# Second convolution of a graph layer: own products of the first two groups first; last feed-forward turn stored by row blocks

**Profiler page.** One profiled execution on the slowest core, in us unless ns is written; L12 is line 12 of the kernel. 1 busy time (PEld: TensorE's weight loads), 2 busy tenths in 40 slices (PEclk: granted clock), 3 DMA queues, 4 the chain that ended last, 5 costly groups with the idle time before them and its releaser, 6 DMA issues.

```text
span 3115.8 us, 76806 instructions
## 1 busy us (share of the span) xinstructions
PE 3010.6 (97%) x23436; PEld 2905.3 (93%) x23437; DVE 2341.6 (75%) x7803; ACT 1940.2 (62%) x3933; POOL 2052.9 (66%) x2341
## 2 busy tenths in 40 slices
PE   2999999999998999999999998999999999999998
PEld 2999999999998999999999988898999999989997
DVE  7888888888875999999999987876555555555543
ACT  2988888888884666666666655444544445445443
POOL 5666666666645565656666555777777777777873
PEclk9999999999999999999999999999999999999999
DMA  5777777777766888888888873211222112222220
GB/s 136 189 194 191 194 195 194 195 194 194 192 175 176 239 238 235 241 235 241 232 240 237 238 215 89 51 42 41 48 42 46 41 40 47 43 45 51 45 50 22
DMA packets 471653, 448.14 MB, mean 144 GB/s; under 512 B 172093, under 2 KB 426780, under 8 KB 471574
## 3 DMA queue, kind: packets, MB, share of 16 engines
q1 hardware_dynamic: 341574, 259.34, 29.9%
q0 software_dynamic: 127600, 184.74, 24.8%
q10 hardware_dynamic: 2400, 3.15, 0.3%
HBM read 316.97 MB, written 130.37 MB: 144 GB/s over the span
## 4 chain that ended last, share of the span: by engine, by line
PE 76%; POOL 11%; issue 8%; DVE 2%; DMA 1%; ACT 1%; SPq 1%; POOLq 0%; DVEq 0%; ACTq 0%
PE ps L1514 15%; PE ps L1516 15%; PE ps L1515 15%; PE ps L1528 14%; PE ps L1521 6%; POOL sb_HB L422 4%; PE ps L1668 3%; PE ps L1669 3%; PE ps L1670 3%; POOL sb_SG L422 2%; POOL result L504 2%; POOL rest_rows L511 2%; PE ps L1543 2%; POOL sb_pool_scrap L386 0%; POOL sb_G L422 0%
## 5 line engine op out<-in xcount | busy, mean ns | idle before, releaser
L422 POOL DMA_INDIRECT sb_G<-hidden,sb_idx x500 | 522.8, 1046 | 215.8 <-issue 174.8
L422 POOL DMA_INDIRECT sb_G<-in_x,sb_idx x500 | 523.3, 1047 | 175.4 <-issue 175.1
L714 DVE TENSOR_TENSOR sb_U<-ps,sb_U 128x500 fp32r<-128x500 f32 x800 | 501.7, 670 | 179.9 <-ACT sb_U L1282 179.0
L1282 ACT ACTIVATE sb_U<-ps 128x500 fp32r<-128x500 f32 x800 | 436.3, 587 | 264.3 <-PE ps L1528 200.9
L1528 PE MATMUL ps<-sb_S,sb_G 128*128 128x100 f32 x4000 | 483.2, 277 | 36.2 <-ACT sb_G L1301 21.6
L1528 PEld LDWEIGHTS ps<-sb_S,sb_G 128*128 128x128 f32 x4000 | 470.6, 195 | 37.8 <-issue 20.1
L1161 DVE TENSOR_TENSOR sb_U<-sb_GL,sb_U 128x500 fp32r<-128x500 f32 x408 | 277.5, 682 | 268.6 <-ACT sb_U L1447 266.1
L1514 PE MATMUL ps<-sb_f_hi,sb_U 128*125 128x256 f32 x1632 | 464.5, 285 | 8.0 <-DVE sb_U L1161 7.7
L1515 PE MATMUL ps<-sb_f_lo,sb_U 128*125 128x256 f32 x1632 | 460.0, 282 | 0.0
L1516 PE MATMUL ps<-sb_f_hi,sb_U 128*125 128x256 f32 x1632 | 459.3, 281 | 0.0
L1446 ACT ACTIVATE sb_GL<-ps,sb_fb_col 128x500 f32<-128x500 f32 x408 | 277.4, 680 | 230.8 <-PE ps L1670 185.4
(11 more groups left out here) (303 smaller groups left out, 8719.1 us busy)
## 6 DMA issues: line engine op xcount, KB each, us to landing
sb_X<-in_x SPq DMA_DIRECT2D x200, 448.0 KB
hidden<-sb_O SPq DMA_DIRECT2D x100, 448.0 KB
sb_X<-hidden SPq DMA_DIRECT2D x100, 448.0 KB
result<-sb_O SPq DMA_DIRECT2D x100, 448.0 KB
sb_X<-in_x SPq DMA_DIRECT2D x200, 52.0 KB
sb_edge_tab<-edge_records SPq DMA_DIRECT2D x500, 2.0 KB
sb_G<-in_x,sb_idx POOLq DMA_INDIRECT x500
sb_G<-hidden,sb_idx POOLq DMA_INDIRECT x500
```

What stands on the lines that cost most here:

```text
L422: gp.indirect_dma_start(out=out_t[:, j], out_offset=None, in_=table, in_offset=bass.IndirectOffsetOnAxis(ap=offsets[:, j:j + 1], axis=0), ...
L714: v.tensor_tensor(lo[:, s, d, :], banks[bank][:, 0:GN], hi[:, s, d, :].bitcast(fp32), ALU.subtract).then_inc(e["lo"], 1)
L1282: s_.activation((XTH if own else ATH)[:, s, d, :], banks[bank][:, 0:GN], ACT.Copy).then_inc(e["hi"], 1)
```

**Timings so far.**

| what | value |
|---|---|
| time, median of 3 runs | 3121.41 us (3117.27 to 3121.88) |
| time of the profiled execution | 3117.58 us |
| span of the profiled execution | 3115.8 us |
| granted TensorE clock over the span | 0.991 |
| TensorE matmuls busy | 3010.6 us, 97% |
| VectorE, ScalarE, GpSimd busy | 2341.6, 1940.2, 2052.9 us |

**Task.**

```python
# x: 50000 x 256, edges src -> dst: 50000
def conv(x, W_l, b, W_r):                      # mean over incoming edges
    agg = segment_sum(x[src], dst) / max(count, 1)
    return agg @ W_l + b + x @ W_r
n = layernorm(x)
h = relu(conv(n, W1_l, b1, W1_r))              # first convolution
x = x + conv(h, W2_l, b2, W2_r)                # second convolution
y = layernorm(x)
w = y @ wr + br                                # router
sel = top_k(w, 25000)[: 25000 - 1]             # half of the rows
f = (gelu(y[sel] @ w1 + fb1) @ w2 + fb2) * w[sel]
out = y with f added at the rows sel, plus x
```

**Modification.** In the second convolution TensorE now transposes groups 0 and 1, takes the own products of both (with the bias for two row blocks in one matmul), then sums the neighbours of both, and then takes the neighbours' dense products of group 0, the inputs of group 2, and the neighbours' dense products of group 1. VectorE and ScalarE write their parts in the same order, and ScalarE scales S for both groups first. The steady loop is as before. In the last feed-forward turn each of the four row blocks has a PSUM bank of its own and a semaphore step of its own; VectorE finishes it alone, and GpSimd, which has read the row numbers ahead, stores it alone.

```diff
@@ -119,6 +119,7 @@
         over_sum = sb("over_sum", [1, 1 + OVER_MAX])
         bad, rcp = sb("bad", [R, NG]), sb("rcp", [R, 2, TN])
         ASK_BANK = (None, 0, 5, 6)
+        LAST_BANKS = (6, 7, 4, 5)
         SG = sb("SG", [R, 2, TN, 4])
         w_sel = sb("w_sel", [R, 2, TN])
         ig, iq, isc = (sb(n, [R, 2, TN], u32) for n in ("ig", "iq", "isc"))
@@ -171,7 +172,7 @@
         fa, fb = sems("fa_", fix_names), sems("fb_", fix_names)
         b = sems("b_", "h0 h1 x0 x1 ga0 ga1 st0 st1 idx S Sw T A D hi lo x1s stats aggr sqrt rstd nmr dot prod tab base")
         c = sems("c_", "step counted total cand octs over8 over rest_in stat_out max8 tab8 idx sidx g0 g1 sc0 sc1 "
-                       "x2 T hiT loT h1 gelu hlo bb tied m2a m2b y")
+                       "x2 T hiT loT h1 gelu hlo bb tied m2a m2b y m2k yk")
         ctx.enter_context(nc.allow_non_contiguous_dma(reason="a few columns of the set-up"))
         block = ctx.enter_context(nc.Block())
 
@@ -550,8 +551,16 @@
                 store_selected(2 * i, 0)
                 fetch_selected(2 * i + 4, 0, i + (1 - REST_PAIR), False, True)
                 store_selected(2 * i + 1, 1)
-            for n in range(3):
-                store_selected(2 * pairs + n, n % 2)
+            for n in range(2):
+                store_selected(2 * pairs + n, n)
+            pool.wait_ge(c["sc0"], 16 * TN * (pairs + 1))
+            gp.tensor_copy(isc[:, 0, :], n_tab[:, ds(TN * (2 * pairs + 2), TN)]).then_inc(c["sidx"], 1)
+            wait_apart(c["sidx"], 2 * pairs + 3)
+            for k in range(TN):
+                pool.wait_ge(c["yk"], k + 1)
+                gp.indirect_dma_start(out=out, out_offset=bass.IndirectOffsetOnAxis(ap=isc[:, 0, k:k + 1], axis=0),
+                                      in_=YO[:, 0, k, :], in_offset=None,
+                                      bounds_check=N - 1, oob_is_err=False).then_inc(c["sc0"], 16)
             for s in range(2):
                 pool.wait_ge(c[f"sc{s}"], 16 * TN * (pairs + (2 - s)))
 
@@ -705,12 +714,12 @@
 
                 dve.sem_inc(f["free"], 1)
 
-            def low_parts(g, s, e, blocks):
+            def low_parts(g, s, e, blocks, behind=0):
 
                 for n in blocks:
                     own, d, bank = operand(e, n)
                     hi, lo = (XTH, XTL) if own else (ATH, ATL)
-                    dve.wait_ge(e["hi"], 2 * KD * g + n + 1)
+                    dve.wait_ge(e["hi"], 2 * KD * g + n + 1 + behind)
                     v.tensor_tensor(lo[:, s, d, :], banks[bank][:, 0:GN], hi[:, s, d, :].bitcast(fp32),
                                     ALU.subtract).then_inc(e["lo"], 1)
 
@@ -957,8 +966,12 @@
             dve.wait_ge(fa["done"], 1)
             edge_ends(0, 0, b, True)
             edge_ends(1, 1, b, True)
-            turn_b(0, 0, 0, True)
-            turn_b(1, 1, 0, True)
+            low_parts(0, 0, b, range(KD))
+            low_parts(1, 1, b, range(KD), -KD)
+            low_parts(0, 0, b, range(KD, 2 * KD), KD)
+            edge_ends(2, 0, b, False)
+            low_parts(1, 1, b, range(KD, 2 * KD))
+            edge_ends(3, 1, b, False)
             with dve.Fori(0, NG // 4 - 2) as i:
                 for n in range(4):
                     turn_b(4 * i + n + 2, n % 2, 2 * i + 1 + n // 2, False)
@@ -1171,6 +1184,15 @@
                     last = v.scalar_tensor_tensor(YO[:, s, k, :], banks[6 + m][0:R, (k % 2) * D:(k % 2) * D + D],
                                                   w_sel[:, s, k:k + 1], BB[:, s, k, :], ALU.mult, ALU.add)
                 last.then_inc(c["y"], 1)
+
+            def result_last(n, s, turn):
+
+                dve.wait_ge(c["bb"], n + 1)
+                dve.wait_ge(c[f"sc{s}"], 16 * TN * turn)
+                for k in range(TN):
+                    dve.wait_ge(c["m2k"], k + 1)
+                    v.scalar_tensor_tensor(YO[:, s, k, :], banks[LAST_BANKS[k]][0:R, 0:D], w_sel[:, s, k:k + 1], BB[:, s, k, :],
+                                           ALU.mult, ALU.add).then_inc(c["yk"], 1)
 
             def between(n, place):
 
@@ -1206,10 +1228,12 @@
                     add_c(n + 1, 1 - s)
                 if search:
                     between(n, 3)
-                result_c(n, s, turn, first, 0)
-                if not last:
+                if last:
+                    result_last(n, s, turn)
+                else:
+                    result_c(n, s, turn, first, 0)
                     low_c(n + 1)
-                result_c(n, s, turn, first, 1)
+                    result_c(n, s, turn, first, 1)
 
             norm_c(0, 0, 0, True)
             low_c(0)
@@ -1418,7 +1442,13 @@
 
             repair(fa, False)
             edge_weights(0, 0)
-            for g in range(4):
+            edge_weights(1, 1)
+            high_parts(0, 0, b, True, range(KD))
+            high_parts(1, 1, b, True, range(KD))
+            high_parts(0, 0, b, True, range(KD, 2 * KD))
+            high_parts(1, 1, b, True, range(KD, 2 * KD))
+            edge_weights(2, 0)
+            for g in range(2, 4):
                 turn_b(g, g % 2, g // 2, g)
             with act.Fori(2, NG // 2 - 3) as i:
                 turn_b(2 * i, 0, i, 4)
@@ -1600,6 +1630,25 @@
                     ask(4 + 2 * s + 1, asked, lane_cnt[:, :])
                 dense(s, 0, "w2l", "w2r", b["D"], asked)
 
+            def own_b(s):
+                for m in range(TN // 2):
+                    t.matmul(banks[4 + 2 * s + m][0:R, :].rearrange("p (n d) -> p n d", n=2), ones_r[:, 0:R],
+                             bias_r[:, :, :].broadcast_to([P, 2, D]), start=True, stop=False)
+                for k in range(TN):
+                    o = banks[4 + 2 * s + k // 2][0:R, (k % 2) * D:(k % 2) * D + D]
+                    for d in range(KD):
+                        at = slice(R * k, R * k + R)
+                        three(o, XTH[:, s, d, at], XTL[:, s, d, at], w_hi["w2r"][:, d, :], w_lo["w2r"][:, d, :], False)
+
+            def edges_b(s, done):
+                for k in range(TN):
+                    o = banks[4 + 2 * s + k // 2][0:R, (k % 2) * D:(k % 2) * D + D]
+                    for d in range(KD):
+                        at = slice(R * k, R * k + R)
+                        last = three(o, ATH[:, s, d, at], ATL[:, s, d, at], w_hi["w2l"][:, d, :], w_lo["w2l"][:, d, :],
+                                     d == KD - 1 and k % 2 == 1)
+                last.then_inc(done, 1)
+
             def repair(f, second):
                 pe.wait_ge(q["fix_ok"], 1)
                 num = pe.value_load(fix_num[0:1, 0:1], min_val=0, max_val=NG)
@@ -1628,10 +1677,23 @@
 
             pe.wait_ge(a["h"], NG)
             repair(fa, False)
-            inputs_b(0, 0, 0, True)
-            for g in range(2):
-                inputs_b(g + 1, (g + 1) % 2, (g + 1) // 2, False)
-                outputs_b(g, g % 2, True)
+            for s in range(2):
+                pe.wait_ge(b[f"h{s}"], 32)
+                if s:
+                    pe.wait_ge(b["lo"], KD)
+                transposes(XN[:, s], b["T"])
+            for s in range(2):
+                pe.wait_ge(b["lo"], KD * (s + 1))
+                own_b(s)
+            for s in range(2):
+                pe.wait_ge(b[f"ga{s}"], 16 * TE)
+                pe.wait_ge(b["Sw"], s + 1)
+                if s:
+                    pe.wait_ge(b["lo"], 3 * KD)
+                neighbours(GB[:, s], s, b["A"])
+            edges_b(0, b["D"])
+            inputs_b(2, 0, 1, False)
+            edges_b(1, b["D"])
             with pe.Fori(1, NG // 2 - 3) as i:
                 for s in range(2):
                     inputs_b(2 * i + s + 1, 1 - s, i + s, False)
@@ -1679,15 +1741,21 @@
                         answered(3)
                     if first and k == 0:
                         pe.wait_ge(b["x1s"], NG)
-                    if not first and k % 2 == 0:
+                    if last_turn and k < 2:
+                        pe.wait_ge(c["y"], 2 * n - 1 + k)
+                    if not first and not last_turn and k % 2 == 0:
                         pe.wait_ge(c["y"], 2 * n - 1 + k // 2)
                     o = banks[6 + k // 2][0:R, (k % 2) * D:(k % 2) * D + D]
+                    if last_turn:
+                        o = banks[LAST_BANKS[k]][0:R, 0:D]
                     for h in range(KH):
                         if k == 0:
                             pe.wait_ge(c["hlo"], KH * n + h + 1)
                         at = slice(R * k, R * k + R)
                         last = three(o, HTH[:, h, at], HTL[:, h, at], f2_hi[:, h, :], f2_lo[:, h, :], h == KH - 1, h == 0)
-                    if k % 2:
+                    if last_turn:
+                        last.then_inc(c["m2k"], 1)
+                    elif k % 2:
                         last.then_inc(c["m2a" if k == 1 else "m2b"], 1)
                         between(2 + k // 2)
```

**Effect.** New time over old: 0.9986, so close to no change.

| what | before | after |
|---|---|---|
| median of 22 runs each | 3120.89 us (3117.09 to 3127.72) | 3116.12 us (3113.39 to 3122.51) |
| ratio after / before | | 0.9986, 95% interval 0.998 to 0.9993 |
| profiled execution | 3117.58 us | 3115.72 us |
| its span | 3115.8 us | 3114.0 us |
| granted TensorE clock over the span | 0.991 | 0.992 |

The kernel became faster by 0.14%, or 4.4 us by the ratio (interval 2.2 to 6.2 us; the two medians lie 4.8 us apart).

A forecast was written before the change was run, and what follows sets the result against it. The prediction took TensorE, busy for 97% of the span, to set the end. Its sum was 3121.4 - 0.2 (convolution) - 5.6 (tail) = 3115.6 us, put at 3115.3 given the run spread, range 3111.0 to 3118.5.

The forecast's parts named there:

- The tail: Last feed-forward turn: three stores go under the remaining matmuls, and the last store is issued 5.6 us sooner, at about 3104.3.
- the landing of the last store: End of the kernel: the time from the last store's issue to its landing stays as before.
- The start of the convolution: Second convolution: own products fill TensorE's first wait, but GpSimd's cast for group 2 comes 3.3 us later; lead mostly given back.
- the term of 0.2 us gained at the convolution: Second convolution, group 3: its last gather's 3.5 us of slack less the 3.3 us delay leaves 0.2 us gained.
- A change within 0.2%: Whole kernel: time within 0.2% of before, chance 0.49; faster by more 0.47, slower by more 0.04.
- The strongest way to slower: Second convolution: own products and group 0's neighbours stay at half clock, gathers 11 us late, 7.7 beyond slack; time 3123.5 us.

**Why the prediction was right on the tail and missed part of the convolution.**

**The main cause.** The kernel became 4.4 us faster (ratio 0.9986, interval 0.998 to 0.9993) because in the last feed-forward turn three of the four result stores are issued while TensorE still works. From the end of the last matmul to the end of the span it took 12.66 us before and 7.27 us after. With the last turn's change alone the tail was 7.29 us and the kernel 4.1 us faster (1.2 to 6.9); with the second convolution's change alone the tail was 12.65 us and the kernel not faster (ratio 1.0007, 0.9998 to 1.0016). The tail's 5.4 us, less the 1.1 us that the convolution's new order lost on average in its traces come near the measured 4.4 us.

**The tail: right to within 0.2 us.** The prediction put three of the last four stores under the remaining matmuls, with one short VectorE operation ahead of the fourth, and so the last store 5.6 us sooner. The tail became 5.4 us shorter. Before, the four stores stood in a row behind VectorE's last operation, 1.5 us each (1.2 us and 0.3 us to the next). The prediction allowed 0.5 us from VectorE's end to the last store; it took 0.9 us (3107.24 to 3108.16). With the changed kernel's stores held until all row blocks were finished the tail was 11.82 us, so 4.5 us are the three stores and 0.8 us the shorter VectorE step together with the row numbers read ahead. That the landing of the last store stays as it was held too: from the begin of its instruction on GpSimd to the end of the span it took 5.9 us before (3109.86 to 3115.8) and 5.8 us after (3108.16 to 3114.0). The Trainium skill, in "Perfetto Trace Analysis", section "DMA Instruction — SWDGE (GPSIMD)", says that the end the profiler gives for such an instruction is that of making the descriptors, and not of moving the data. The trace agrees: the instruction shows 1.20 us, and the store landed 2.4 us after its begin, so 1.2 us after its end. The other 3.4 us to the end of the span come behind the landing (3.5 us before).

**The start of the convolution: the mechanism right, its size off.** The prediction said that moving own products into TensorE's first wait gains almost nothing, because GpSimd may fetch group 2 only when group 0's neighbours are summed, and these now come later. That is what the runs show. GpSimd's cast for group 2, the step ahead of that group's gathers, came 18.0 us after the first transposes (forecast 17.4, before 14.1), and TensorE reached group 3's neighbours 34.6 us after them (before 34.5). One reordering tests it: with group 0's neighbours summed between the two groups' own products the cast came at 14.1 us again and the transposes of group 6 at 59.7 us instead of 62.6. That is one trace, but it lies below all three of the new order (60.9 to 64.0 us). Its kernel took 3111.86 us, with the tail's change too, against 3115.33 us with the tail's change alone; their intervals against the kernel before overlap (0.9968 to 0.9988, 0.9978 to 0.9996), so these times only agree in direction. The own products were the same matmuls there. Those of group 0, which begin at half clock, took 4.5 us instead of 5.2, so the clock made 0.6 us of the 3.9 us by which the cast came sooner; the other 3.3 us are group 1's own products, moved behind the sum.

**The step that failed** is the term of 0.2 us gained at the convolution. It was worked out at group 3 alone and with one landing time, 2.8 us from the issue of a group's last gather to its use. In the changed kernel group 4's last gather was issued at 989.37 and used at 994.85, 5.5 us later, and TensorE waited for it. Against the old order TensorE was 0.1 us behind at group 3's neighbours, 0.8 us at group 4's, 1.1 us at group 5's, and 1.2 us at the transposes of group 6. The trace of before already had such landings: by its semaphore records group 4's gathers landed 6.5 us and group 5's 5.2 us after the last one's issue, and TensorE didn't wait only because it came 8.0 and 9.3 us after it. From the first transposes to those of group 6 three traces of the new order took 60.9, 62.6 and 64.0 us, and two of the old one 61.36 and 61.40 us: on average 1.1 us lost where 0.2 us gained was forecast, with a spread of 3.1 us among the three. The Trainium skill, in "DMA: Bandwidth & Descriptors", section "Anatomy of one DMA — SWDGE (gpsimd) path", gives about 2.0 us of setup and completion for one such transfer, beside the moving of the data, and calls it about constant. Here 2.8 us passed from the begin of a group's last gather to its landing while the DMA engines were 52% busy (before, 970 to 980 us), and 8.3 us while they were 94% busy with row loads and stores beside it (group 5 in the reordered kernel, 990 to 1000 us). So no one figure could stand for a landing in this stage, and the measured ones decide.

**The total and the chances.** Forecast 3115.3 us, measured 3116.12 us, inside the range of 3111.0 to 3118.5. That the total came within 0.8 us is partly luck: the convolution's term alone was off by 1.3 us in the traces, and the median of the kernel before was 3120.89 us in the longer series, 0.5 us below the 3121.41 us that the sum began with. A change within 0.2% had the higher chance, by 0.49 against 0.47 for faster by more. The strongest way to slower, gathers 11 us late because all own products and group 0's neighbours stay at half clock, did not come about: the granted clock was 0.50 from 956 to 960 us, 0.66 from 960 to 962 and 1.00 from 962 us on, and group 1's own products took 3.3 us.

**What to carry to other kernels.**

At the end of a kernel, cut the last result so that all but one of its stores are issued under the remaining matmuls: each store that was in a row behind the last matmul cost 1.5 us here, and three of them made 4.5 of the 5.4 us.

Before filling a wait with other work, ask which engine the waiting work releases when it is done. Here the neighbour sum frees the buffers that GpSimd gathers into, so work put ahead of it delayed the gathers of groups 2 to 4; with one group's part of the same work put just behind it, the gathers started as early as before. Where a lead is measured against a transfer, take the slowest landing in the trace and not the first, and look at later groups too: their waits can be hidden by the lead itself.

A gain of 5 us in 3,100 can't be read from the spans of two executions. Cut the span at points that both kernels have, and compare stretch by stretch.

**What the runs showed of the hardware.**

The stretch from the transposes of group 6 in the second convolution to the last transposes has the same code in all kernels, and took 2066.57, 2067.79, 2067.75, 2068.55, 2069.10 and 2071.39 us in six traces: up to 4.8 us of difference with nothing changed, nearly as much as the tail's gain. What makes this difference was not tried.

A hand-over to GpSimd that came 3 to 4 us late ended once in a gain of 0.5 us and twice in a loss, of 1.2 and 2.6 us (60.9, 62.6 and 64.0 us against 61.4). A group's gathers landed 2.8 to 8.3 us after the last one's issue (groups 0 to 5, six traces), and with a lead shorter than that TensorE waited for the late ones; the DMA engines are 87% busy in the stage that follows (1000 to 1200 us).
